# Stage beginnings re-ordered in a two-layer transformer kernel, and a narrower first block of score rows

### Which function is being tuned?

```python
# first attention: H = 16, D = 64
scores = jnp.einsum('bqhd,bkhd->bhqk', q, k) / attn_scale
scores = jnp.where(causal[None, None], scores, jnp.float32(IGNORE))
pattern = jax.nn.softmax(scores, axis=-1)
z = jnp.einsum('bkhd,bhqk->bqhd', v, pattern)
out = jnp.einsum('bqhd,hdm->bqm', z, W_O) + b_O
...
# second attention: 16 heads of 16 columns
scores = jnp.einsum("bhsd,bhtd->bhst", q, k) / jnp.sqrt(jnp.float32(Dh))
attn = jax.nn.softmax(jnp.where(mask == 0, -jnp.inf, scores), axis=-1)
...
# last block
x = x + _attention(_rmsnorm(x, g1), wq, wk, wv, wo)   # rotary, causal, 4 key heads
```

### What does the change do?

The score rows of the first query block are made 128 columns wide instead of 256. The loads of the output weights in the projection stage go from the sync engine to the pool engine, with a semaphore of their own, and TensorE waits for them only ahead of their own transposes. In the two later attentions the memsets of QS and KS are cut by group: those of group 0 stay at the beginning, the others go to the pool engine behind it; and the six key loads of group 0 of the first sequence are issued by the scalar engine instead of the sync engine. In the rotary stage VectorE's first norms stand ahead of its wait for the weights.

```diff
-                        made = max(w, 2 * P)
-                        pe.matmul(ps[:, at:at + made], Q1[:, s, qt * P:(qt + 1) * P], K1[:, s, 0:made],
+                        pe.matmul(ps[:, at:at + w], Q1[:, s, qt * P:(qt + 1) * P], K1[:, s, 0:w],
                                   start=True, stop=False)
-                        pe.matmul(ps[:, at:at + made], Q_hi[:, pair % 2, qt * P:(qt + 1) * P], K2[:, s, 0:made],
+                        pe.matmul(ps[:, at:at + w], Q_hi[:, pair % 2, qt * P:(qt + 1) * P], K2[:, s, 0:w],
                                   start=False, stop=False)
...
+    def clear_rows(self, eng, tile, g, value, signal, done=None):
+        per = tile.shape[1] // GROUPS
+        for e in range(2):
+            eng.memset(tile[e * HALF:e * HALF + DH1, per * g:per * (g + 1), :].bitcast(F32), value).then_inc(signal, 1)
+            if done is not None:
+                eng.wait_ge(signal, done + e + 1)
     def set_queries(self, dve):
-        for e in range(2):
-            dve.memset(self.QS[e * HALF:e * HALF + DH1, :, :].bitcast(F32), 0.0).then_inc(self.queries_set, 1)
+        self.clear_rows(dve, self.QS, 0, 0.0, self.queries_set)
     def set_keys(self, pool):
-        for e in range(2):
-            pool.memset(self.KS[e * HALF:e * HALF + DH1, :, :].bitcast(F32), 1.0).then_inc(self.keys_set, 1)
-            pool.wait_ge(self.keys_set, e + 1)
+        self.clear_rows(pool, self.KS, 0, 1.0, self.keys_set, 0)
         pool.memset(self.maxes[:, :, :].bitcast(F32), 0.0).then_inc(self.keys_set, 1)
         pool.wait_ge(self.keys_set, 3)
+        for g in range(1, GROUPS):
+            self.clear_rows(pool, self.KS, g, 1.0, self.keys_set, self.set_before(g - 1))
+            self.clear_rows(pool, self.QS, g, 0.0, self.keys_set, self.set_before(g - 1) + 2)
+    def set_before(self, g):
+        return 3 + 4 * g
-    def load_group(self, sp, i, g):
+    def load_group(self, sp, i, g, kinds=("q", "k")):
...
+            if what not in kinds:
+                continue
...  (TensorE, second and third attention)
                 pe.wait_ge(self.stack_ld[p // 2], STACK_LD * (i + 1))
+                if i == 0:
+                    pe.wait_ge(self.keys_set, self.set_before(p // 2))
...  (sync, second and third attention)
-                    heads.load_group(sp, i, g)
+                    heads.load_group(sp, i, g, ("q",) if i == 0 and g == 0 else ("q", "k"))
...  (scalar, second and third attention)
+            heads.load_group(act, 0, 0, ("k",))
             act.preload_act_table_set("natural_log_exp_and_others")
...  (projection stage: the eight w_o loads, from sync to pool)
-                    sp.dma_start(slots[:, g % 2, :, :],
...
             load_mask(0)
+            for c in range(DC):
+                for g in range(GROUPS):
...
+                    pool.dma_start(slots[:, g % 2, :, :],
...
-            pe.wait_ge(wts_ld, 16 * (4 + DC * GROUPS))
+            pe.wait_ge(wts_ld, 16 * 4)
...
             mm.then_inc(turned0, 1)
+            pe.wait_ge(wo_ld, 16 * DC * GROUPS)
             for g in range(PACKED):
...  (rotary stage, VectorE)
+            norm_a.statistics(dve, 0, passed, lambda t: rows_of(X, 0, t))
+            first_norm(0, 0)
+            second_norm(0, 0)
             dve.wait_ge(wts_ld, 16 * N_LD)
...
             ins.then_inc(wts_ready, 1)
...
-            norm_a.statistics(dve, 0, passed, lambda t: rows_of(X, 0, t))
-            first_norm(0, 0)
-            second_norm(0, 0)
```

More of the change, by code:

```diff
@@ L1309, in phase_ffn_l1_projections @@
         q_hi, q_lo = sb("q_hi", [P, DC, S], F32R), sb("q_lo", [P, DC, S], F32R)
-        built, wts_ld, steps_ps, turned0, setup_sem = (
-            sem(n) for n in ("built", "wts_ld", "steps_ps", "turned0", "setup"))
+        built, wts_ld, wo_ld, steps_ps, turned0, setup_sem = (
+            sem(n) for n in ("built", "wts_ld", "wo_ld", "steps_ps", "turned0", "setup"))
         passed, dve_steps = sem("passed"), sem("dve_steps")
@@ L1346, in _ @@
                              w.rearrange("(c p) m -> p c m", p=P)).then_inc(wts_ld, 16)
-            for c in range(DC):
-                for g in range(GROUPS):
-                    slots = raw_o[:, c, g // 2 * P:(g // 2 + 1) * P].rearrange("p (j e d) -> p e j d", e=2, d=DH1)
-                    sp.dma_start(slots[:, g % 2, :, :],
-                                 w_o[c * P:(c + 1) * P, g * GROUP * DH1:(g + 1) * GROUP * DH1].rearrange(
-                                     "p (j d) -> p j d", d=DH1)).then_inc(wts_ld, 16)
             sem.start(sp, k_out, v_out, mask_rows_out, mask_cols_out, q_out)
@@ L1424, in _ @@
             load_mask(0)
+            for c in range(DC):
+                for g in range(GROUPS):
+                    slots = raw_o[:, c, g // 2 * P:(g // 2 + 1) * P].rearrange("p (j e d) -> p e j d", e=2, d=DH1)
+                    pool.dma_start(slots[:, g % 2, :, :],
+                                   w_o[c * P:(c + 1) * P, g * GROUP * DH1:(g + 1) * GROUP * DH1].rearrange(
+                                       "p (j d) -> p j d", d=DH1)).then_inc(wo_ld, 16)
             norm.root(pool, 0, passed, minus_half)
@@ L1926, in _ @@
         def _(dve):
[L1927 to L1933, removed]
             sem.start(dve, k_ready, q_ready, lo_ready)
@@ L1950, in _ @@
             second_norm(0, 0)
+            dve.wait_ge(wts_ld, 16 * N_LD)
+            for w, turned, n in ((wq, wq_turned, H1), (wk, wk_turned, KV)):
+                src = w[:, :, :].rearrange("p c (h e d) -> p (c h) e d", h=n, e=2)
+                dst = turned[:, :, :].rearrange("p c (h e d) -> p (c h) e d", h=n, e=2)
+                dve.tensor_scalar(dst[:, :, 0, :], src[:, :, 1, :], -1.0, None, ALU.mult)
+                ins = dve.tensor_copy(dst[:, :, 1, :], src[:, :, 0, :])
+            ins.then_inc(wts_ready, 1)
             def body(i, has_next):
```

### What does the profiler show before the change?

The page is one execution under the profiler, slowest core; times in us unless marked ns, Lnnn a source line. Parts: engine busy times, 40 slices in busy tenths (PEclk is TensorE's granted clock), DMA queues, the critical chain, the costliest instruction groups (busy, mean ns, idle before and its releaser), DMA issues. The chain is left out here.

```text
span 2642.8 us, 45987 instructions
## 1 busy us (share of the span) xinstructions
PE 2300.2 (87%) x15521; PEld 1560.4 (59%) x15589; DVE 1887.9 (71%) x3594; ACT 1499.1 (57%) x2725; POOL 918.6 (35%) x1003
## 2 busy tenths in 40 slices
PE   2899999999996785999999588799997589999998
PEld 1677777777774553333333244455554478888886
DVE  7877887787774885888888377677774556666664
ACT  2777777676772342777777211466664444545443
POOL 3555455555542112011111111123334134445453
PEclk8999999999998987899999698899998689999999
DMA  7444444443442774333332023322220444445442
GB/s 177 104 87 99 94 91 100 93 101 84 90 96 55 244 250 165 111 116 98 98 98 71 22 75 95 98 72 68 75 67 26 127 134 151 147 142 151 143 147 49
DMA packets 219415, 284.94 MB, mean 108 GB/s; under 512 B 53535, under 2 KB 131616, under 8 KB 219200
## 3 DMA queue, kind: packets, MB, share of 16 engines
q1 hardware_dynamic: 203520, 248.30, 34.4%
q0 software_dynamic: 15680, 33.88, 5.2%
HBM read 156.15 MB, written 64.55 MB: 84 GB/s over the span
## 5 line engine op out<-in xcount | busy, mean ns | idle before, releaser
L386 POOL TENSOR_SCALAR l_row_probs<-l_row_probs,l_sums_inv 128x384 f32<-128x384 f32 (+2 forms) x384 | 364.9, 965 | 391.5 <-DVE l_sums_inv L509 391.5
L1130 DVE TENSOR_REDUCE l_maxes<-l_ps 128x2 fp32r<-128x1024 f32 x256 | 311.4, 1222 | 65.2 <-PE l_ps L1008 61.8
L1183 ACT ACTIVATE l_probs<-l_ps 128x1024 f32<-128x1024 f32 x256 | 258.1, 1022 | 91.8 <-PE l_ps L1047 91.4
L604 ACT ACTIVATE l_row_probs<-l_ps,l_minus_max 128x512 f32<-128x512 f32 (+3 forms) x512 | 263.4, 538 | 11.7 <-DVE l_minus_max L492 11.5
L1130 DVE TENSOR_REDUCE sa_maxes<-sa_ps 128x2 fp32r<-128x1024 f32 (+3 forms) x256 | 204.0, 821 | 80.3 <-PE sa_ps L1016 80.2
L492 DVE TENSOR_REDUCE l_minus_max<-l_ps 128x1 f32<-128x512 f32 (+3 forms) x512 | 218.3, 485 | 48.3 <-PE l_ps L742 48.3
L1183 ACT ACTIVATE sa_probs<-sa_ps 128x1024 f32<-128x1024 f32 (+1 forms) x192 | 165.8, 879 | 82.5 <-PE sa_ps L1056 82.5
L738 PE MATMUL l_ps<-l_K,l_Q 128*128 128x256 f32 (+2 forms) x512 | 205.6, 402 | 0.3 <-ACT l_row_probs L604 0.3
L756 PE MATMUL l_ps<-ident,l_row_probs 128*128 128x128 f32 x1280 | 165.3, 276 | 7.4 <-POOL l_row_probs L386 3.9
L740 PE MATMUL l_ps<-l_K,l_Q_hi 128*128 128x256 f32 (+2 forms) x512 | 167.5, 327 | 0.0
L629 ACT ACTIVATE l_probs<-l_ps 128x1024 f32<-128x1024 f32 x128 | 132.6, 1036 | 57.1 <-PE l_ps L756 57.1
(11 more groups left out here) (367 smaller groups left out, 5735.5 us busy)
## 6 DMA issues: line engine op xcount, KB each, us to landing
ex_raw<-in_L_ffn_w_dram SPq DMA_DIRECT2D x171, 256.0 KB, 3.6
l_K<-l_K_hi SPq DMA_DIRECT2D x256, 128.0 KB, 2.3
l_Q<-l_Q_hi SPq DMA_DIRECT2D x128, 128.0 KB, 2.3
l_Q<-l_Q_lo SPq DMA_DIRECT2D x128, 128.0 KB, 2.3
l_QS<-l_q SPq DMA_DIRECT2D x192, 64.0 KB, 2.2
l_KS<-l_k SPq DMA_DIRECT2D x192, 64.0 KB, 2.2
sa_QS<-sa_q SPq DMA_DIRECT2D x192, 64.0 KB, 2.2
l_v<-kv_V SPq DMA_DIRECT2D x8, 1024.0 KB, 6.6
```

Of the source, the lines that this page charges most:

```text
L386: pool.tensor_scalar(part, part, sums_inv[:, n % 2, qt:qt + 1], None, ALU.mult).then_inc(scaled, 1)
L604: act.activation(row_probs[:, n % 2, to:to + w], ps[:, at:at + w], ACT.Exp, bias=minus_max[:, n % 2, qt:qt + 1], accum_out=sums[:, n % 2, ...
L1130: dve.tensor_reduce(self.maxes[:, n % 3, slot:slot + HALF + 1:HALF], ps[:, to:to + 2 * BANK].rearrange("p (e m) -> p e m", e=2)[:, :, off: ...
L1183: act.activation(self.probs[:, n % 4, :, to:to + w], ps[:, at:at + 2 * BANK].rearrange("p (e m) -> p e m", e=2)[:, :, 0:w], ACT.Exp, scale ...
```

### How long did it take before?

| what | value |
|---|---|
| time, median of 3 runs | 2642.3 us (2639.18 to 2643.52) |
| profiled execution, its own time | 2644.62 us |
| its span in the trace | 2642.8 us |
| PE busy, share of the span | 2300.2 us, 87% |
| DVE busy | 1887.9 us, 71% |
| ACT busy | 1499.1 us, 57% |
| POOL busy | 918.6 us, 35% |
| PE busy between 100 and 700 us (first attention) | 568.6 of 600 us |

### What did the forecast say?

TensorE was taken to bound the first attention, and the slowest load or clear each of four stage beginnings; 1 + 6.5 + 3.7 + 7 + 3.3 = 21.5 us off gave 2621 us, 2611 to 2629 in 8 of 10 cases.

### Did it help?

The kernel needs nearly the same time, 0.43% less.

The changed kernel takes 2632.22 us (median of 6 runs, 2629.82 to 2633.08) against 2642.69 us (6 runs). The ratio is 0.9957, 95% interval 0.9946 to 0.9969: faster by 8.2 to 14.3 us, where 21.5 us were forecast. The time lies just above the forecast's upper bound of 2629 us.

What follows compares the result with a forecast made beforehand.

Steps and rivals of the forecast that it cites:

- first attention, narrow block: First attention: halving the columns of two matmuls per head saves 0 to 3 us over 128 heads, taken as 1.
- projections, output weights on another queue: Projection stage: TensorE's first transposes no longer wait for the output weights, needed some 5 us later; 6.5 us off.
- second attention, loads on two queues, clears cut: Second attention's start: key loads issued in parallel with the queries, clears a quarter as long; 3.7 us off.
- rotary, norms ahead of the wait for the weights: Rotary stage: first norms, over 10 us of work, fill VectorE's 8.53 us idle; 7 us off after its start-up.
- third attention, as the second: Third attention's start: the second clear of QS goes, then the loads end last; 3.3 us off, not 6.
- the issue time of the keys: Second attention: TensorE starts when the keys land; their issues take 3.98 us behind the queries.
- the second clear: Third attention's start: the second clear of QS takes 3.47 us after an equal one.
- the 7.35 us of the moved issues: Projection stage: the output weights' issues take 7.35 us on the sync queue behind the other weights.
- would bring the output weights just in time: Projection stage: the pool queue should just bring the output weights in time, needed only some 5 us later.
- mostly buy nothing: First attention: a narrow matmul seems held up by its weight load, so halved columns gain little, 1 us.
- the 0.12 us that the forecast read: First attention: a 256-wide matmul was said to hold TensorE 0.12 us, from its start to the next one's.
- its wait for the last table: Rotary stage: VectorE idles 8.53 us for the last table, a wait the first norms now fill.

### Why was the prediction wrong?

The forecast was 21.5 us less; the kernel became 8 to 14 us faster. The direction was right, and the gain was forecast at about twice its size. By stages, the forecast and the traces of the two kernels (us; one execution each):

| stage | forecast | traces |
|---|---|---|
| first attention, narrow block | -1 | +2.1 |
| projections, output weights on another queue | -6.5 | -3.6 |
| second attention, loads on two queues, clears cut | -3.7 | -1.1 |
| rotary, norms ahead of the wait for the weights | -7 | -9.2 |
| third attention, as the second | -3.3 | -0.3 |

The main cause of the measured gain is the re-ordered stage beginnings: with them alone, and the score block left wide, the kernel was 9.2 to 15.9 us faster, with the narrow block alone between 1.8 us faster and 3.2 slower. Within the beginnings the largest single piece is the rotary stage's norms ahead of the wait for the weights: alone 2.1 to 7.1 us, by the trace 6.6 us of that stage, TensorE's first transpose 12.0 instead of 19.2 us after the stage's first load. The output weights' move alone brought 0.8 to 5.5 us. The two attentions' beginnings alone brought nothing that the times can tell from zero (within 2.4 us either way).

Point by point:

- Second and third attention, 3.7 and 3.3 us: this is the step that failed most, 7 us of forecast against 1.4 us in the traces, and 0.0 (within 2.4 us) measured with this part alone. The forecast took the issue time of the keys, and in the third attention the second clear, straight off TensorE's start. In the second attention the issue time was saved (7.9 to 4.1 us for the twelve loads), and in the third the clears no longer end last, as forecast. But the forecast kept the landing time of 2.2 us that loads had when issued one behind the other. On two queues the loads overlap, and the keys of the second attention land 4.1 us after issue, those of the third 3.6 instead of 1.8. TensorE started 1.8 and 1.3 us earlier, not 3.7 and 3.3. With the masks, values and next loads held back the second attention's start moved by only 0.15 us, so there it is the twelve loads themselves that get in each other's way; in the third attention it moved by 0.9 us, so what is loaded behind them has a share there. The Trainium skill ("DMA: Bandwidth & Descriptors", Issuing engines are not separate DMA queues) has it that loads issued by several engines run on the same transfer engines and interleave, and that only the issue time is saved. The second attention's trace agrees, with 3.8 us of issue saved and about 2 us of it given back in landing.
- The same two stages gave back part of the rest, a path that the forecast left out: it took time off TensorE's start as time off the stage's end. TensorE works at half clock, 1.2 GHz, at first, and counted from the stage's first load the clock rose at the same time in both kernels: after 37.7 and 37.6 us in the second attention, after 17.3 and 17.2 in the third. So TensorE worked 29.5 us at half clock instead of 27.8, and 9.7 instead of 8.5, and by ScalarE's rows the lead fell from 1.8 to 1.1 us and from 1.3 to 1.0. In the third attention another 0.7 us went near its end, some 362 us in, where the clock was at 1.2 GHz for 3 to 4 us in the four traces with this part, and at that place in none of the others.
- Projection stage, 6.5 us: mis-sized. The forecast took nearly all of the 7.35 us of the moved issues as the gain. But what TensorE waits for once the output weights are out of the way is the last of the other four weights, and in the trace of the kernel before it already landed 6.0 us after its issue at 831.0 us, at 837 us, only 3.5 us ahead of TensorE's start at 840.5. The view of transfers showed this beforehand. In the changed kernel TensorE started 3.6 us earlier in its stage; with the move alone 2.4 us earlier. Over the traces the start lies between 5.7 and 9.8 us into the stage with the same code, so 6.5 us is the best case and not the likely one. That the pool queue would bring the output weights just in time held: TensorE waited 0.62 us for them in the changed kernel (3.3 us in the trace where its first start came earliest).
- First attention, narrow block: the halved columns "mostly buy nothing", 1 us off. The mechanism holds, though the 0.12 us that the forecast read is the second of the two wide matmuls; the first held TensorE for 0.18 us. With 128 columns each of the block's three matmuls takes 0.11 to 0.12 us, the pace of the weight loads, and the block 0.34 us instead of 0.36. The first attention still came out 2.1 us longer in the trace, 1.7 of them by a spell of 3 to 4 us at half clock (1.2 GHz) near its end. A kernel with the wide block had that spell too, so it is not shown to come from the narrow block, and the timed runs can tell neither a gain nor a loss from zero.
- Rotary stage, 7 us: right in mechanism, as VectorE's norms now fill its wait for the last table, and right in size by TensorE's start (7.1 us earlier) and by the stage with this part alone (6.6 us shorter). The 9.2 us of the changed kernel are in part luck: 2.6 us of them come with the attentions' part, which the forecast did not expect there.

What stays open: the parts timed alone add up to about 7 us (by their ratios 4.5 + 3.2 + 0.0 less 0.8), less than the 8 to 14 us of the whole change, though the intervals overlap. By the lengths of the stages that they change, one execution each, they come to 10.7 us (6.6 for the norms, 2.4 for the output weights, 3.9 for the attentions' part with the rotary stage behind it, less 2.2 for the narrow block), near the 12.3 of the whole. Of those 3.9 us, 2.6 lie in the rotary stage: in all four traces with the attentions' part the clock rose 6.1 to 6.6 us after TensorE's start in the rotary stage, in the four without it 8.6 to 9.4 us. Why a change of two other stages' beginnings goes with that stays open.

### What carries over to other kernels?

When a load is moved out of a wait, ask what lands next before its whole wait is counted as gain: the gain ends at the second-latest transfer, and its issue and landing are in the view of transfers. Loads spread over two issuing engines saved issue time alone here; carry the landing time over only if as many transfers will be in flight as before. Where a stage begins at half clock, look at what moment the clock rises: time gained at the start is worth less if that moment does not move. The surest gain at a stage's beginning was work that needs none of the stage's loads, put ahead of the wait.

### What did the runs show of the hardware?

- Three matmuls, each with its own 128-column weight load, took 0.34 us together with the first two 128 columns wide and 0.36 with them 256 wide; single ones lasted 275 ns at 128 columns and 282 to 335 at 256.
- Waits of TensorE of about 1 us, twice within some 3 us, were followed by 3 to 4 us at half clock in some batches and by none in others, at the same place of the program.
- In eight traces the clock of the second attention rose 37.1 to 37.7 us after the stage's first load and that of the third 17.2 to 17.3, with TensorE's first matmul anywhere between 8.0 and 9.9, and between 6.7 and 8.8 us.
- Twelve loads of 64 KB into 16 partitions each landed 2.2 us after issue one behind the other and 3.6 to 4.4 us on two queues.
- An issue of the sync engine took 1.40 to 2.05 us instead of 0.38 to 0.47 where it overlapped GpSimd's issue of a load of 512 KB, in seven traces, and in none when that load was held back.
- The same four weight loads let TensorE start between 5.7 and 9.8 us after the first issue, in three traces of the same stage code.
